# Attention scores from 128-row to 64-row contractions, two row halves of the array side by side

**Trace summary.** The page is one execution under the profiler, slowest core; times in us unless marked ns, Lnnn a source line. Parts: engine busy times, 40 slices in busy tenths (PEclk is TensorE's granted clock), DMA queues, the critical chain, the costliest instruction groups (busy, mean ns, idle before and its releaser), DMA issues. The chain is left out here.

```text
span 834.5 us, 16060 instructions
## 1 busy us (share of the span) xinstructions
PE 718.0 (86%) x4873; PEld 520.4 (62%) x4873; DVE 574.7 (69%) x1605; ACT 525.8 (63%) x1078; POOL 479.5 (57%) x677
## 2 busy tenths in 40 slices
PE   4899999999999999999997688889999999987700
PEld 1566665655656656566664465688788888876600
DVE  2777777777777776767772666758878778775536
ACT  1176756666566667576665576438788787876504
POOL 5265645655555546564544755552788788887520
PEclk8699999999999999999998989999999999999955
DMA  3412214225242061421601700082576675665343
GB/s 107 94 34 73 56 31 129 57 78 95 50 119 64 19 152 35 122 57 31 141 1 58 245 15 1 13 301 77 139 185 156 170 183 152 172 178 145 70 114 101
DMA packets 52902, 83.86 MB, mean 100 GB/s; under 512 B 10561, under 2 KB 35009, under 8 KB 47841
## 3 DMA queue, kind: packets, MB, share of 16 engines
q1 hardware_dynamic: 38160, 42.58, 19.7%
q0 software_dynamic: 14672, 40.43, 18.3%
HBM read 51.51 MB, written 18.90 MB: 84 GB/s over the span
## 5 line engine op out<-in xcount | busy, mean ns | idle before, releaser
L600 ACT ACTIVATE pexp<-ps 128x512 f32<-128x512 f32 (+1 forms) x384 | 194.1, 528 | 133.2 <-PE ps L701 129.6
L819 DVE TENSOR_REDUCE rmax<-ps 128x2 f32<-128x256 f32 (+3 forms) x256 | 207.8, 820 | 85.6 <-PE ps L688 81.7
L577 POOL TENSOR_SCALAR_AFFINE_SELECT pexp<-pexp 128x256 f32<-128x256 f32 x256 | 98.1, 407 | 174.1 <-ACT pexp L600 170.9
L701 PE MATMUL ps<-qk,km 128*128 128x512 f32 (+3 forms) x512 | 177.4, 392 | 1.6 <-ACT pexp L600 1.5
L684 PE MATMUL ps<-km,qk 128*128 128x128 f32 (+3 forms) x512 | 133.6, 343 | 7.3 <-DVE rmax L819 4.6
L701 PEld LDWEIGHTS ps<-qk,km 128*128 128x128 f32 x512 | 89.5, 193 | 78.1 <-ACT pexp L600 61.8
L1565 DVE TENSOR_TENSOR hl<-h,hh 128x256 fp32r<-128x256 f32 (+1 forms) x180 | 90.2, 517 | 33.9 <-ACT hh L1193 31.3
L1104 POOL DMA_INDIRECT accd<-early_sb,idx x58 | 96.1, 1656 | 28.7 <-issue 15.9
L684 PEld LDWEIGHTS ps<-km,qk 128*128 128x128 f32 x512 | 88.3, 195 | 21.5 <-DVE rmax L819 9.0
L715 PE MATMUL ps<-pexp,vaug 128*32 128x512 f32 (+3 forms) x1024 | 95.7, 448 | 2.4 <-POOL pexp L577 2.4
L1094 POOL DMA_INDIRECT xg<-xd,idx x58 | 60.7, 1046 | 33.1 <-DVE idx L1540 17.3
(11 more groups left out here) (228 smaller groups left out, 1580.3 us busy)
## 6 DMA issues: line engine op xcount, KB each, us to landing
qk<-den SPq DMA_DIRECT2D x96, 128.0 KB, 2.4
wd<-w_own SPq DMA_DIRECT2D x8, 1024.0 KB, 6.7
w_stage<-w SPq DMA_DIRECT2D x18, 256.0 KB, 6.2
xq<-xT SPq DMA_DIRECT2D x8, 256.0 KB, 3.2
xv<-xT SPq DMA_DIRECT2D x8, 256.0 KB, 2.9
xres<-xr SPq DMA_DIRECT2D x8, 256.0 KB, 2.9
xd<-xn SPq DMA_DIRECT2D x8, 256.0 KB, 4.3
accd<-early_sb SPq DMA_DIRECT2D x8, 256.0 KB, 3.6
```

Of the source, the lines that this page charges most:

```text
L577: nc.gpsimd.affine_select(out=blk, in_=blk, compare_op=ALU.is_ge, fill=0.0, base=0, pattern=[[0, 2], [1, P]], channel_multiplier=-1).then_ ...
L600: nc.scalar.activation(pexp[:, g % 2, u, first:first + width], ps[:, 3 + k, 0:width], ACT.Exp, scale=SCALE).then_inc(b_exp, 1)
L701: last = nc.tensor.matmul(ps[:, 3 + k, at:at + S - P * i], km[:, g, u, P * i:P * (i + 1)], qk[:, g, P * i:S], start=(at == 0), stop=True, ...
L819: nc.vector.tensor_reduce(rmax[:, g % 2, i, 2 * jp:2 * jp + 2], scores, AX.X, ALU.max).then_inc(a_max, 1)
```

**Old kernel.**

| what | value |
|---|---|
| time, median of 3 | 838.87 us (834.58 to 840.38) |
| profiled execution: time, span | 836.36 us, 834.5 us |
| PE busy | 718.0 us (86%) |
| PE weight loads busy | 520.4 us (62%) |
| DVE busy | 574.7 us (69%) |
| ACT busy | 525.8 us (63%) |
| POOL busy | 479.5 us (57%) |

**Computes.**

```python
q = _apply_rope(split_heads(x @ Wq.T), cos, sin)      # 16 heads, 8 wide
k = _apply_rope(split_heads(x @ Wk.T), cos, sin)
v = split_heads(x @ Wv.T)
scores = jnp.einsum('bhqd,bhkd->bhqk', q, k) / jnp.sqrt(jnp.float32(D_K))
scores = jnp.where(causal, scores, jnp.float32(-1000000000.0))
probs = jax.nn.softmax(scores, axis=-1)
attn = jnp.einsum('bhqk,bhkd->bhqd', probs, v)
x = _layernorm(x + attn.reshape(b, s, D_MODEL) @ Wo.T)
...
x = _layernorm(x + experts(x))
```

**Change tried.** The rows of a group are dealt anew: the rows of two heads lie in partitions 0 to 63, those of the other two in 64 to 127. Exponents and scores become matmuls over 64 rows. While exponents use one half of the rows, the scores use the other, and in the second part of a step the two kinds alternate. The matmuls' number and their columns stay, but the two mask matmuls of an even score step become one of 256 columns. The key copies of single heads are no longer computed: the DMA that fills `qk` writes the keys into rows that are zero (or minus one, for the maxima) elsewhere, two head-specific copies a half. Ten DMAs fill a group instead of three. The maxima go from PSUM by ScalarE to a small tile of eight rows (`top`), and from there by two DMAs to their rows. The high and low parts of the rotated q and k are made one step later. A count behind attention compares with token positions by multiples of 256 up to the number of tokens instead of up to eight of them.

```diff
-SUM_AT, HI_AT, LO_AT = ((3, 1), (10, 0)), ((1, 0), (1, 1)), ((2, 0), (2, 1))
+SUM_AT, HI_AT, LO_AT = ((3, 1), (10, 0)), ((2, 0), (2, 1)), ((3, 0), (3, 1))
...
-    jp, order = divmod(2 * (s % 4) + k, NC)
-    return lag, g, jp, MAX_ORDER[order], 8 * g + 4 * jp + order
+    half, order = divmod(2 * (s % 4) + k, NC)
+    return lag, g, 1 - half, MAX_ORDER[order], 8 * g + 4 * half + order
...
-        qk = sb("qk", [P, NG + 2, S], F32R)
-        km = sb("km", [P, NG, 4, S], F32R)
+        qk = sb("qk", [P, 3, NG, S], F32R)
+        top = sb("top", [8, 2, S], F32R)
+        zrows = sb("zrows", [P // 4, S])
...
-                        if later(t, lag) or to >= 2:
-                            after(km_dve, 4 * (t + lag) + to - 1)
-                            after(km_pool, 4 * (t + lag) + to - 1)
-                            after(km_act, 8 * (t + lag) + 2 * to - 2)
                         elif to == 0:
                             after(stacks_ready, 1)
+                            after(constants, 1)
                         if to == 0:
                             after(rope_lo, 2 * (t + lag + 1))
-                        rows = slice(32 * to, 32 * to + 32)
-                        step = NG + to % 2 - to
-                        for r, (first, apart) in enumerate(((1, 1), (0, 2), (1, 2))):
-                            sp.dma_start(qk[32 * r:32 * r + 32, to:to + step + 1:step, :].bitcast(F32),
-                                         den[rows, first:first + apart + 1:apart, :].bitcast(F32)).then_inc(fill[to], 16)
-
+                        for r, (q, k) in enumerate(((1, 2), (0, 2), (1, 3))):
+                            sp.dma_start(qk[r:P:4, 0, to, :].bitcast(F32),
+                                         den[32 * to:32 * to + 32, q, :].bitcast(F32)).then_inc(fill[to], 16)
+                            for jp in range(2):
+                                sp.dma_start(qk[4 * jp + r:P:8, 1 + jp, to, :].bitcast(F32),
+                                             den[32 * to + jp:32 * to + 32:2, k, :].bitcast(F32)).then_inc(fill[to], 16)
+                        sp.dma_start(qk[3:P:4, 0, to, :].bitcast(F32), zrows[:]).then_inc(fill[to], 16)
+
+                    if has(t, lag := int(g == 3)):
+                        to = (g + 1) % NG
+                        after(m_out, 4 * (t + lag) + to + 1)
+                        for x in range(2):
+                            sp.dma_start(qk[64 * x + 3:64 * x + 16:4, 0, to, :].bitcast(F32),
+                                         top[4 * x:4 * x + 4, to % 2, :].bitcast(F32)).then_inc(q_top[to], 16)
                     if g == 3 and has(t, 3):
...
-                if u == 2 and k == 0 and (which := group_after(t, g, 3)) is not None:
-                    lag, to = which
-                    pool.wait_ge(fill[to], 48 * (t + lag + 1))
-                    nc.gpsimd.tensor_tensor(km[:, to, 2, :], qk[:, NG + to % 2, :].bitcast(F32),
-                                            heads[:, 2:3].to_broadcast([P, S]), ALU.mult).then_inc(km_pool, 1)
-                if u == 1 and k == 0 and (which := group_after(t, g, 3)) is not None and later(t, which[0]):
-                    lag, to = which
-                    pool.wait_ge(b_done, 48 * (t + lag - 1) + 12 * to + 12)
-                    pool.sem_inc(pool_step, 1)
-                    pool.drain()
-                    nc.gpsimd.memset(qk[MROW:P, to, :].bitcast(F32), 0.0).then_inc(zeroed, 1)
...
-                            act.wait_ge(fill[g], 48 * n)
+                            act.wait_ge(fill[g], 160 * n)
                     nc.scalar.activation(den[:, 1 + w, :], rsum[:, w, :], ACT.Copy).then_inc(rope_hi, 1)
-                if s % 4 in (2, 3) and k == 0 and (which := group_after(t, s // 4, 3)) is not None:
-                    lag, g = which
-                    j = 2 * (s % 4) - 3
-                    act.wait_ge(fill[g], 48 * (t + lag + 1))
-                    nc.scalar.activation(km[:, g, j, :], qk[:, NG + g % 2, :].bitcast(F32), ACT.Copy,
-                                         scale=heads[:, j:j + 1]).then_inc(km_act, 1)
                 if has(t, 0) and at == V_AT:
...
-                    nc.scalar.activation(qk[MROW:P, g, :], ps[MROW:P, MISC, :], ACT.Copy).then_inc(m_out, 1)
+                    if g == 0 and has(t, 0):
+                        act.wait_ge(q_top[2], 32 * (t + 1))
+                    if g == 1 and later(t, 0):
+                        act.wait_ge(q_top[3], 32 * t)
+                    if g > 1:
+                        act.wait_ge(q_top[g - 2], 32 * (t + 1))
+                    nc.scalar.activation(top[:, g % 2, :], ps[0:8, MISC, :], ACT.Copy).then_inc(m_out, 1)
...
-            def maxima(t, s, k):
+            def score_wait(t, s, k):
                 if (step := maxima_of(t, s, k)) is None:
                     return
-                lag, g, jp, i, number = step
-                if number % 4 == 0:
-                    if jp == 0:
-                        pe.wait_ge(km_dve, 4 * (t + lag) + g + 1)
-                    else:
-                        pe.wait_ge(km_pool, 4 * (t + lag) + g + 1)
-                    pe.wait_ge(km_act, 8 * (t + lag) + 2 * g + jp + 1)
-                    if jp == 0 and later(t, lag):
-                        pe.wait_ge(zeroed, 4 * (t + lag - 1) + g + 1)
+                lag, g, _, _, number = step
+                if number % 8 == 0:
+                    pe.wait_ge(fill[g], 160 * (t + lag + 1))
                 if later(t, lag) or number >= 2:
                     pe.wait_ge(a_max, 32 * (t + lag) + number - 1)
+
+            def score(t, s, k, j):
+                if (step := maxima_of(t, s, k)) is None:
+                    return
+                _, g, x, i, number = step
                 width = P * (i + 1)
-                for j in range(2):
-                    bank, at = (0, j * width) if number % 2 == 0 else (1 + j, 0)
-                    nc.tensor.matmul(ps[:, bank, at:at + width], qk[:, g, P * i:P * (i + 1)],
-                                     km[:, g, 2 * jp + j, 0:width], start=(at == 0), stop=False, skip_group_check=True)
-                for j in range(2):
-                    bank, at = (0, j * width) if number % 2 == 0 else (1 + j, 0)
-                    last = nc.tensor.matmul(ps[:, bank, at + P * i:at + width], idb[:], maskb[:], start=False, stop=True,
-                                            skip_group_check=True)
+                bank, at = (0, j * width) if number % 2 == 0 else (1 + j, 0)
+                rows = slice(64 * x, 64 * x + 64)
+                nc.tensor.matmul(ps[:, bank, at:at + width], qk[rows, 0, g, P * i:P * (i + 1)], qk[rows, 1 + j, g, 0:width],
+                                 start=(at == 0), stop=False, skip_group_check=True)
+
+            def causal(t, s, k):
+                if (step := maxima_of(t, s, k)) is None:
+                    return
+                i, number = step[3:]
+                width = P * (i + 1)
+                if number % 2 == 0:
+                    last = nc.tensor.matmul(ps[:, 0, 0:2 * width].rearrange("p (j n) -> p j n", j=2)[:, :, P * i:width], idb[:], maskb[:],
+                                            start=False, stop=True, skip_group_check=True)
+                else:
+                    for j in range(2):
+                        last = nc.tensor.matmul(ps[:, 1 + j, P * i:width], idb[:], maskb[:, 0, :], start=False, stop=True,
+                                                skip_group_check=True)
                 last.then_inc(a_done, 1)
 
             def exponents(t, s, k):
+                if not has(t, 0):
+                    return
                 g, u = divmod(s, 4)
                 if u == 0 and k == 0:
-                    pe.wait_ge(m_out, 4 * t + g + 1)
+                    pe.wait_ge(q_top[g], 32 * (t + 1))
                 step = 3 * s + k
                 if later(t, 0) or step >= 3:
                     pe.wait_ge(b_exp, 48 * t + step - 2)
+                x, j = divmod(u, 2)
+                rows = slice(64 * x, 64 * x + 64)
                 at = 0
                 for i in BSTEPS[k]:
-                    last = nc.tensor.matmul(ps[:, 3 + k, at:at + S - P * i], km[:, g, u, P * i:P * (i + 1)],
-                                            qk[:, g, P * i:S], start=(at == 0), stop=True, skip_group_check=True)
+                    last = nc.tensor.matmul(ps[:, 3 + k, at:at + S - P * i], qk[rows, 1 + j, g, P * i:P * (i + 1)],
+                                            qk[rows, 0, g, P * i:S], start=(at == 0), stop=True, skip_group_check=True)
                     at += S - P * i
                 last.then_inc(b_done, 1)
...
-                        last = nc.tensor.matmul(ps[:, MISC, P * c:P * (c + 1)], rmax2[:, c, :], idr[:], start=True, stop=True)
+                        last = nc.tensor.matmul(ps[0:8, MISC, P * c:P * (c + 1)], rmax2[:, c, :], idr[:], start=True, stop=True)
...
-                    for k in range(3):
-                        if has(t, 0):
```

(103 more changed lines are left out.)

**After the run.** New time over old: 1.0249, so slower.

The changed kernel takes 856.88 us (854.27 to 861.37, four runs) where the one before takes 837.57 us (four runs): a ratio of 1.0249, 95% interval 1.0218 to 1.0281. It is slower by about 19 us. The profiled execution took 854.27 us, with a span of 852.5 us.

A forecast was written before the change was run, and what follows sets the result against it. The prediction took TensorE to bound attention: 0.5 plus 0.15 us saved a step, less shape changes, net 0.3 to 0.4, times 128: 38 to 51 us. It took 38 for waits on VectorE: 801 us, range 765 to 843.

The forecast's parts named there:

- the overlap saves 0.65 us a step, changes of shape cost 0.2 to 0.3: Attention step: exponents hidden behind wide scores save about 0.5 us, first exponents 0.15; two or three shape changes cost 0.1 each.
- TensorE is at full clock: Attention: TensorE, busy 62.21 of 65 us at full clock, sets the pace; no loss from a lower clock was put in.
- the extra DMAs and the hop of the maxima have steps of slack: Attention: the added fill DMAs and the moving of maxima to their rows have steps of slack; no cost put in.
- ScalarE, VectorE and GpSimd are relieved but are not the limit: Attention: removing the head copies frees these three engines, which are not the limit; no gain put in.
- The rival that was named: Attention step: half loads run in turn, shape changes drain the array; 0.2 us longer, 26 in all, 865 us; slower 0.16.

**Why the prediction was wrong.**

The prediction took 838.9 us to 801 on the strength of one sum: row halves that work side by side save 0.3 to 0.4 us in each of 128 steps. The kernel came out at 857 us.

**The main cause of the slowdown** is that the data reach the matmuls later: ten fill DMAs a group stand on one queue, and in front of them a wait that a reordered slot brought in. With three fills in place of ten (the low parts' products left out) and TensorE's instructions as they are, the kernel took 827.2 us, 30 us less than 856.9 and 10 less than the kernel before. Of 18.0 us between the spans 14.9 lie ahead of the first exponential (41.9 to 56.8 us), and attention gained nothing to pay for them (414.2 to 418.0 us from first to last exponential). Three things make both, and each was taken away alone:

- *An order on GpSimd.* The low part of rotated q and k was moved to a slot where it stands behind a rotary sum of the sequence after it. In the prologue that sum waits for a projection, and the first fill is issued at 24.12 us instead of 16.32. With the low part put ahead of the sum alone the kernel took 842.0 us, 15 us less; the first exponential comes 6.0 us earlier, and attention is 13.7 us shorter.
- *Ten issues on one queue.* Each issue holds SP's queue for about 0.6 us, whether it moves 32 KB or 128 KB. A fill takes 6.2 us instead of 2.0, and the rows of maxima stand behind it. With the DMAs that bring the maxima to their rows left out the kernel took 838.9 us; with three fills in place of ten it took 827.2 us.
- *TensorE's clock.* With 64-row matmuls the granted clock is 0.91 on average from 100 to 430 us, with stretches at 0.50, that is 1.2 GHz. With the same kernel over 128 rows it is 0.99, the waits for maxima rows are still there (1.2 to 1.8 us), and the kernel took 843.0 us: with all else as changed, the use of row halves cost 14 us.

The three overlap, so their prices don't add up: some of the clock's falls come behind these waits, and at a lower clock the prologue is longer. With three fills and the low part first together the kernel took 816.9 us, 40 us less, where 30 and 15 would be 45.

**Step: the overlap saves 0.65 us a step, changes of shape cost 0.2 to 0.3.** The mechanism was right, the size was not. (0.65 less 0.2 to 0.3 is 0.35 to 0.45, and not the 0.3 to 0.4 that the sum went on with.) Side by side at full clock the same step took 2.09 us with 64 rows and 2.29 with 128: the two clusters of scores and exponents save 0.30 and 0.08 us, and the way from the mask back to 64 rows costs 0.18 more (0.22 against 0.04). Net 0.20 us, times 128 about 26 us instead of 38 to 51. Over two whole sequences at full clock it is 0.15 us a step, about 19 us, since TensorE then waits more for the other engines, as the prediction had said that it might. The prediction hid the exponents that stand beside the two wide scores wholly behind them, where a row half still has two loads and two matmuls to do in turn. The Trainium skill, page "TensorEngine Tiling (Array Packing)", section "Key Properties", says that tiles load and multiply in parallel and that a change of tiling mode drains the array. The trace agrees with the first: loads of the two halves begin within 10 ns of each other. The 0.22 us after the mask fit the second, but no run shows the drain by itself.

**Step: TensorE is at full clock.** This was read from the kernel before (1.00 in attention) and carried over without a word. It is the term that was missing. From 100 to 430 us a mean of 0.91 between levels of 1.00 and 0.50 means 0.09 / 0.50 = 18% of the time, about 59 us, at half clock. What that costs: with three fills the seventh sequence took 56.1 us at a mean of 0.76, so some 27 us at half clock, and 45.0 us at full clock in the kernel that also makes the low part first. That is 11 us for 27; by it, 59 us cost about 24 us (an estimate), more than the 19 us that the overlap brings. So attention came out no shorter, and over 128 rows it was 7.0 us shorter (411.0 against 418.0 us). The Trainium skill, page "TensorE: Matmul & The Clock Gate", section "What's actually happening", says that activity is what lifts the throttle. The falls behind waits fit that, but busy time as the profile shows it is not all: in the prologue with 64 rows the clock stayed at 0.50 from 35 to 60 us while TensorE was busy for 24.2 of the 25 us, and three later falls came behind no wait longer than 0.35 us. The number of rows counts, or something that goes with it: after like waits the clock stayed with 128 rows and fell with 64.

**Step: the extra DMAs and the hop of the maxima have steps of slack.** This was wrong, and no reckoning was given for it. What counts is the queue's order. The rows for the third group are ready to be sent (copied by 229.8 us in the sequence shown) while SP is busy with ten issues of another fill (231.55 to 237.76 us), and TensorE waits 1.74 us for them. With the low part made earlier the fill begins earlier, and these waits fall from 5.6 to 1.1 us.

**Step: ScalarE, VectorE and GpSimd are relieved but are not the limit.** The runs bear it out. With three fills and 128 rows, so without any use of halves, attention took 399.3 us from first to last exponential where it took 414.2 before. But that is TensorE's own time: over three sequences in the middle its busy time fell from 157.0 to 150.8 us and its idle time only from 6.8 to 5.9. One mask matmul less, another order of the matmuls and the maxima's rows in another shape are part of that kernel; which of them gives how much was not measured.

**What was left out: the prologue.** The prediction multiplied a step by 128 and asked nothing of the chain to the first exponential. That chain alone, 14.9 us, is most of the slowdown. The rival that was named, weight loads of the halves one after another and a step 0.2 us longer, gave 865 us and so comes near the measured time, but by luck: the halves load together, and the step is shorter at full clock.

What stays open: why the clock falls with half the rows. Number, order and columns of the matmuls are the same with 128 rows, but a step is also 0.2 us longer there, so the array is at work for a larger share of it; the runs do not part the two.

**What to carry to other kernels.**

Before a saving per step is multiplied, walk the chain to the first step: a reordered slot that is free in the steady state can wait for a whole projection in the prologue. Count DMA issues on a queue and multiply by the issue time seen in the trace (0.6 us here), and ask which small, urgent transfer stands behind the large ones in program order. And when matmuls are made to use less of the array, read the granted clock again: here the same matmuls over 128 rows, one after another and 0.20 us longer in a step at full clock, made a kernel that was 14 us faster.

**What the runs showed of the hardware.**

- Row halves of the array load and stream side by side: three exponents beside two 512-column scores took 0.66 us against 0.96 us over all rows. From the start of a mask over 128 rows to the next score it was 0.22 us with 64 rows, 0.04 with 128.
- After waits of 1.3 to 1.8 us the granted clock went to 0.50 in several places with 64-row matmuls, once for about 27 us, and three times in the changed kernel behind no wait longer than 0.35 us. With 128-row matmuls after waits of 1.2 to 1.8 us it stayed at 1.00; it fell behind one of 2.10 us. In the prologue with 64 rows it stayed at 0.50 from 35 to 60 us, with TensorE busy for 24.2 of the 25 us.
- The issue of a DMA with strided partitions held SP's queue for about 0.6 us, with 16 rows of 2 KB as with 32.
